# Row maxima of a masked attention turned before they are split, with another order on VectorE and other places for the projections

## The edit

The maxima of a group are transposed first, as 16 columns of full fp32 values (tile and head), and split afterwards: ScalarE writes the high rows, VectorE the low rows, both from the transposed result. The rows are put in place by eight DMAs a group instead of four, and `pick` selects its rows in the new order. The projections get other slots, the transposes of h come one slot earlier, each projection is issued in three pieces instead of four, and the order of VectorE's calls in a slot is another. The loop starts one slot earlier, and the setup of the v weights moves with it. What follows is the diff, shortened.

```diff
-    FIRST_SLOT = -12
+    FIRST_SLOT = -13
-    JOBS = ("k0", "q1", "k1", "v0", "v1", "o0", "o1", "q0")
-    JOB_OF = (1, 1, 1, 1, 1, -1, -1, 2)
-    H_AT = 4
+    JOBS = ("v0", "q1", "k1", "o0", "v1", "o1", "q0", "k0")
+    JOB_OF = (1, 1, 1, -1, 1, -1, 2, 2)
+    H_AT = 3
...
-        max_cols = [sb(f"max_cols{g}", [P, TT, P // (2 * TT), 2]) for g in range(DT)]
-        max_rows = [sb(f"max_rows{g}", [P, P]) for g in range(DT)]
+        max_rows = [sb(f"max_rows{g}", [TT * G, 2, P], fp32r) for g in range(DT)]
...
                 for t in range(TT):
                     block_t = slice(t * P, (t + 1) * P)
-                    rows = max_rows[g][t * P // TT:t * P // TT + 2 * G, :]
-                    sp.dma_start(stacks[g][MROW:KROWS, 0, :, block_t].bitcast(fp32),
-                                 rows.unsqueeze(1).to_broadcast([2 * G, G, P])).then_inc(max_stacked[g], 16)
+                    for part in range(2):
+                        rows = max_rows[g][t * G:(t + 1) * G, part, :].bitcast(fp32)
+                        to = MROW + part * G
+                        sp.dma_start(stacks[g][to:to + G, 0, :, block_t].bitcast(fp32),
+                                     rows.unsqueeze(1).to_broadcast([G, G, P])).then_inc(max_stacked[g], 16)
...
                 if has(b - 1):
                     store(b - 1, 0)
+                    store(b - 1, 1)
                 if has_group(2 * b + 2):
                     stack_maxima(2 * b + 2)
-                if has(b - 1):
-                    store(b - 1, 1)
...
-                wait(pe, max_lo_ready, n + 1)
+                wait(pe, max_taken, (n + 1) * TT * G)
                 guest(s, 1)
-                pe.transpose(ps_max[1][:, :P], max_cols[n % DT][:, :, :, :].rearrange("p t i c -> p (t i c)"),
+                pe.transpose(ps_max[1][:TT * G, :P], row_max[n % DT][:, :, :].rearrange("p t j -> p (t j)"),
                              ident[:, :]).then_inc(max_turned, 1)
...
-            QK_PASSES = ((0, 1), (2, 3), (4,), (5,))
-            V_PASSES = ((0, 1, 2, 3), (4, 5, 6, 7), (8, 9), (10, 11))
+            PARTS = 3
+            QK_PASSES = ((0, 1), (2, 3), (4, 5))
+            V_PASSES = ((0, 1, 2, 3), (4, 5, 6, 7), (8, 9, 10, 11))
+            O_PASSES = ((0, 1), (2,), (3,))
...
                 unit(s, 3)
-                job(s, 3)
...
-            def split_maxima(s):
-
-                n, t = divmod(s + MAX_AHEAD, TT)
-                if t != TT - 1 or not has_group(n):
-                    return
-                g = n % DT
-                wait(dve, consts_ready, 4)
-                wait(dve, max_taken, (n + 1) * TT * G)
-                wait(dve, max_turned, n - 1)
-                dve.tensor_copy(max_cols[g][:, :, :G, 0].bitcast(fp32r), row_max[g][:, :, :]).then_inc(max_hi_ready, 1)
+            def low_maxima(s):
+                n = group_maxima(s)
+                if n is None:
+                    return
+                rows = max_rows[n % DT]
                 wait(dve, max_hi_ready, n + 1)
-                dve.tensor_tensor(max_cols[g][:, :, :G, 1].bitcast(fp32r), row_max[g][:, :, :],
-                                  max_cols[g][:, :, :G, 0], ALU.subtract).then_inc(max_lo_ready, 1)
+                dve.tensor_tensor(rows[:, 1, :], ps_max[1][:TT * G, :P], rows[:, 0, :].bitcast(fp32),
+                                  ALU.subtract).then_inc(max_rows_ready, 1)
...
             for s in range(FIRST_SLOT, LAST_SLOT):
+                take_out(s)
                 maximum(s, 0)
-                maximum(s, 1)
-                if s == -8:
+                if s == -9:
                     dve.wait_ge(bias_ready, 1)
                 low_part(s)
-                take_out(s)
+                maximum(s, 1)
                 invert(s)
                 maximum(s, 2)
+                low_maxima(s)
+                low_h(s)
                 maximum(s, 3)
                 normalize(s)
-                low_h(s)
-                split_maxima(s)
                 layer_norm(s)
...
-                wait(act, max_stacked[n % DT], n // DT * 64)
-                act.activation(max_rows[n % DT][:, :], ps_max[1][:, :P], ACT.Copy).then_inc(max_rows_ready, 1)
+
+                wait(act, max_stacked[n % DT], n // DT * 128)
+                act.activation(max_rows[n % DT][:, 0, :], ps_max[1][:TT * G, :P], ACT.Copy).then_inc(max_hi_ready, 1)
...
-                if has(b) and b > 0 and f in (2, 3):
-                    norm(b, (2 * f - 4, 2 * f - 3))
+                if has(b) and b > 0 and f in (1, 2):
+                    norm(b, (2 * f - 2, 2 * f - 1))
```

More of the change, by code:

```diff
@@ L154, in gnn_attention @@
         max_hi_ready = sem("max_hi_ready")
-        max_lo_ready = sem("max_lo_ready")
         max_turned = sem("max_turned")
@@ L240, in _ @@
             sp.dma_start(adj_raw[:, :, :], adj.rearrange("(t p) k -> p t k", p=P)).then_inc(loaded["adj"], 16)
+            load_weight("v", Wv)
             load_weight("o", Wo)
@@ L244, in _ @@
             sp.dma_start(bo_row[:, :], bo.partition_broadcast(P)).then_inc(loaded["bo"], 16)
-            load_weight("v", Wv)
             sp.wait_ge(pick_ready, 3)
@@ L337, in _ @@
             pool.memset(ones[:, :], 1.0).then_inc(consts_ready, 1)
-            for g in range(DT):
-                pool.memset(max_cols[g][:, :, :, :], 0.0).then_inc(consts_ready, 1)
             pool.memset(pick[:, :, :], 0.0).then_inc(pick_ready, 1)
@@ L344, in _ @@
                 pool.affine_select(out=pick[:, :, :], in_=pick[:, :, :], compare_op=ALU.not_equal, fill=-1.0,
-                                   base=-i, pattern=[[-2, G], [0, P]], channel_multiplier=1).then_inc(pick_ready, 1)
+                                   base=-G * i, pattern=[[-1, G], [0, P]], channel_multiplier=1).then_inc(pick_ready, 1)
             pool.wait_ge(loaded["bv"], 16)
@@ L453, in unit @@
                     if j == 0:
-                        wait(pe, max_stacked[g], (b + 1) * 64)
+                        wait(pe, max_stacked[g], (b + 1) * 128)
                 if by_matrix(q):
@@ L507, in job @@
                             wait(pe, h_taken[d], b + 1)
-                        if s == -1:
-                            pe.wait_ge(c_ready, 1)
                     for i in QK_PASSES[part]:
@@ L517, in job @@
                         wait(pe, weights_ready, 3)
+                        for d in range(DT):
+                            wait(pe, h_taken[d], b + 1)
+                        if s == -4:
+                            pe.wait_ge(c_ready, 1)
                     for i in V_PASSES[part]:
@@ L526, in job @@
                         wait(pe, attn_ready, 2 * b + 2)
[L527 to L531, removed]
+                    for i in O_PASSES[part]:
+                        t, g = divmod(i, DT)
+                        rows = slice((2 * n + t) * P, (2 * n + t + 1) * P)
+                        mm = pe.matmul(ps_job[:, t * D:(t + 1) * D], attnT[b % 2][g][:, rows], w_raw["o"][:, g, :],
+                                       start=(g == 0), stop=(g == DT - 1))
+                if part == PARTS - 1:
                     mm.then_inc(job_done[j], 1)
             def value_bias():
-                pe.wait_ge(job_taken["v1"], 1)
+                pe.wait_ge(job_taken["k1"], 1)
                 pe.wait_ge(bv_wide_ready, 1)
@@ L572, in _ @@
                     turn_adj(3)
-                if s == -3:
+                if s == -5:
                     value_bias()
@@ L705, in _ @@
             for s in range(FIRST_SLOT, LAST_SLOT):
+                take_out(s)
                 maximum(s, 0)
-                maximum(s, 1)
-                if s == -8:
+                if s == -9:
                     dve.wait_ge(bias_ready, 1)
                 low_part(s)
-                take_out(s)
+                maximum(s, 1)
                 invert(s)
                 maximum(s, 2)
+                low_maxima(s)
+                low_h(s)
                 maximum(s, 3)
                 normalize(s)
-                low_h(s)
-                split_maxima(s)
                 layer_norm(s)
                 if s == -9:
+                    weight_low("v", 3)
+                if s == -8:
                     dve.wait_ge(loaded["adj"], 16)
@@ L723, in _ @@
                 if s == -5:
-                    weight_low("v", 3)
-                if s == -3:
                     dve.wait_ge(c_done, 1)
@@ L840, in _ @@
                                        scale=-MASK_UNIT).then_inc(maskT_ready, 1)
-                if s == -6:
+                if s == -10:
                     weight_high("v")
```

## The program it belongs to

```python
h = jnp.maximum(_layernorm(x, axis=-1), 0.0)          # x [16, 512, 256], eps 1e-5
q = (h @ Wq + bq).reshape(b, n, H, HD)                # H = 8, HD = 32
k = (h @ Wk + bk).reshape(b, n, H, HD)
v = (h @ Wv + bv).reshape(b, n, H, HD)
scores = jnp.einsum('bqhd,bkhd->bhqk', q, k) / jnp.sqrt(jnp.float32(HD))
scores = scores + (1.0 - adj)[None, None, :, :] * -1000000000.0   # adj [512, 512]
attn = jax.nn.softmax(scores, axis=-1)
out = jnp.einsum('bhqk,bkhd->bqhd', attn, v).reshape(b, n, d)
return x + (out @ Wo + bo)
```

## The kernel as it stood

| | before |
|---|---|
| time, median of 3 runs | 872.99 us (868.29 to 877.94) |
| profiled execution: time / span | 867.4 us / 865.4 us |
| mean granted TensorE clock | 0.933 |
| TensorE busy | 721.8 us (83%), 3805 matmuls |
| VectorE busy | 558.9 us (65%) |
| ScalarE busy | 553.5 us (64%) |
| GpSimd busy | 563.6 us (65%) |
| DMA | 80.82 MB, mean 93 GB/s |

### Profiler output for the unedited kernel

How to read it: one execution, slowest core, us unless ns; L and a number is a source line. 1 busy time by engine, 2 the same in 40 slices (tenths; PEclk the granted TensorE clock), 3 DMA queues, 4 the chain that set the end, 5 groups by cost and what they waited for, 6 DMA issues and landing times. The chain is left out here.

```text
span 865.4 us, 13066 instructions
## 1 busy us (share of the span) xinstructions
PE 721.8 (83%) x3805; PEld 405.9 (47%) x3805; DVE 558.9 (65%) x1479; ACT 553.5 (64%) x1000; POOL 563.6 (65%) x542
## 2 busy tenths in 40 slices
PE   5668888888888889888888888888888888889895
PEld 4435345444444545444454544445454444545342
DVE  3485666867567685667768566776766677666511
ACT  3338566676656667576766758676676767566671
POOL 2117685767667576686857668685766768566783
PEclk8699799999989999999999999999999999999897
DMA  5242324434223444324344442424444242343401
GB/s 158 78 96 65 94 49 113 110 101 126 71 82 77 111 112 101 111 56 109 80 113 111 101 116 60 116 63 113 110 102 125 68 114 62 76 111 89 113 15 61
DMA packets 64453, 80.82 MB, mean 93 GB/s; under 512 B 9216, under 2 KB 39296, under 8 KB 64384
## 3 DMA queue, kind: packets, MB, share of 16 engines
q1 hardware_dynamic: 64384, 79.99, 35.3%
HBM read 19.01 MB, written 8.39 MB: 32 GB/s over the span
## 5 line engine op out<-in xcount | busy, mean ns | idle before, releaser
L588 DVE CUSTOM_DVE_ANT_0 masked_out<-ps_max,mask 128x512 f32<-128x512 f32 x512 | 329.3, 683 | 205.7 <-PE ps_max L406 205.6
L748 ACT ACTIVATE probsT<-ps_prob 128x512 f32<-128x512 f32 x512 | 303.1, 592 | 244.5 <-PE ps_prob L464 236.4
L360 POOL TENSOR_TENSOR sums<-sums,probsT 128x512 f32<-128x512 f32 x256 | 323.2, 1281 | 83.8 <-ACT probsT L748 83.6
L464 PE MATMUL ps_prob<-stacks 104*128 104x512 f32 x512 | 236.2, 461 | 6.2 <-ACT ps_prob L759 6.2
L360 POOL TENSOR_TENSOR sums<-probsT 128x512 f32<-128x512 f32 x128 | 160.0, 1281 | 109.7 <-ACT probsT L748 109.6
L464 PEld LDWEIGHTS ps_prob<-stacks 104*128 104x128 f32 x512 | 102.9, 201 | 135.3 <-issue 111.3
L759 ACT ACTIVATE ps_prob<-maskT 128x512 f32<-128x512 f32 x255 | 153.5, 602 | 8.2
L428 PE MATMUL ps_attn<-probsT,v_sb 128*32 128x512 f32 x1024 | 139.0, 616 | 0.7 <-issue 0.7
L460 PE MATMUL ps_prob<-maskT,mask_diag 128*128 128x512 f32 x257 | 123.4, 480 | 0.2
L529 PE MATMUL ps_job<-wo_raw,attnT 128*128 128x256 f32 x256 | 91.4, 448 | 27.6 <-DVE y L623 24.9
L406 PE MATMUL ps_max<-parts 32*128 32x512 f32 x512 | 66.7, 508 | 11.6 <-DVE hT_lo L631 10.2
(11 more groups left out here) (76 smaller groups left out, 869.5 us busy)
## 6 DMA issues: line engine op xcount, KB each, us to landing
stacks<-parts SPq DMA_DIRECT2D x384, 128.0 KB, 2.8
y<-in_x_dram SPq DMA_DIRECT2D x16, 512.0 KB, 4.2
out_dram<-y SPq DMA_DIRECT2D x32, 256.0 KB, 2.1
x_in<-in_x_dram SPq DMA_DIRECT2D x15, 512.0 KB, 3.9
stacks<-max_rows SPq DMA_DIRECT2D x128, 16.0 KB
adj_raw<-in_adj_dram SPq DMA_DIRECT2D x1, 1024.0 KB, 7.8
x_in<-in_x_dram SPq DMA_DIRECT2D x4, 128.0 KB, 2.1
wq_raw<-in_L_gnn_Wq_dram SPq DMA_DIRECT2D x1, 256.0 KB, 3.5
```

What stands on the lines that cost most here:

```text
L360: pool.tensor_tensor(sums[g][:, j, :], first, probsT[k][:, j, :], ALU.add).then_inc(added, 1)
L464: pe.matmul(dst[:, :], stacks[g][:KROWS, 1, j, k * P:(k + 1) * P], stacks[g][:KROWS, 0, j, :], start=False, stop=True, skip_group_check=no ...
L588: dve.tensor_tensor_reduce(masked_out[j % 2][:, :], ps_max[j][:, :], mask[:, t, :], 1.0, -3e38, ALU.add, ALU.max, row_max[n % DT][:, t, j: ...
L748: act.activation(probsT[k][:, j, :], ps_prob[q % 2][:, :], ACT.Exp).then_inc(probs_ready, 1)
```

## Timing with the edit

The edit saved 8.1% of the run time.

The kernel with the change takes 804.05 us (median of 4 runs, 801.73 to 805.39), beside 875.47 us for the kernel before in runs on the same chips: ratio 0.9193, 95% interval 0.9127 to 0.9259. In the profiled executions the span went from 865.4 to 799.8 us.

A forecast was written before the change was run, and what follows sets the result against it. TensorE was taken as the bound; waits on the projection bank falling from 6.6 to about 2.5 us a batch give 4.1 x 16 = 66 us, less a third leaves 43: 873 - 43 = 830 us, range 802 to 862.

The forecast's parts named there:

- What bounds the kernel: TensorE, busy 86% from 400 to 500 us, idle almost wholly before projections' first pieces; waits 7.2 us a batch.
- The take-out of the output projection ahead of all maxima: On VectorE, ends about 1.37 us earlier; the wait before the second output projection falls from 1.75 to about 0.4 us.
- Splitting turned maxima is a side chain: Splitting row maxima after their transpose was taken to lie off the main path, TensorE's work nearly unchanged; no size given.
- The key projection's wait "should mostly go": TensorE's 1.8 us before a key projection mostly goes, the inversion's slot no longer following a query or key projection.
- The third handed back: A third of 66 us given back for ScalarE's load and the fourth maximum holding the next quad, leaving 43 us.

## Looking back

### Why the prediction was right in its direction and range, and what it missed

The main cause of the 71 us: in the kernel before, two tiny operations on VectorE, the split of a group's row maxima (16 elements a partition), took 0.57 + 1.20 us, by their end times because they waited for GpSimd's additions; they delayed the two maxima and, behind those, the operation that empties the projection bank, so that TensorE stood still up to 1.8 us (2.8 us once) and its clock then fell in part of the batches. The change takes this away in two ways, of which either one is nearly enough. The kernel before with only the new maxima (transposed first, split afterwards) took 819.9 us instead of 875; the same kernel with the two old operations added again, their results unused, took 873.1 us; the kernel before with only the new order on VectorE, the slow splits left in, took 820.0 us instead of 871. The remaining 16 us come from the parts together: in the finished kernel, putting the old maxima back costs 9 us, the old order on VectorE 7 us and the old slots of the projections 22.6 us. The forecast was 830 us, from 802 to 862; the direction held, 804.05 us lies 2 us inside the range, and the gain was 71 us where 43 had been forecast.

**What bounds the kernel: right.** The forecast read TensorE as the bound, with 7.2 us of waits a batch, nearly all for the one projection bank. After the change they are 4.4 us a batch, and 2.8 of the 4.75 us that a batch became shorter are such waits.

**The take-out of the output projection ahead of all maxima: right.** The wait before the second output projection, 1.75 us a batch, was to fall to 0.4; in the new kernel no wait for y, the tile that the output projections are added into, is left, but there a v projection and no longer the first output projection stands ahead of it. With VectorE's new order alone, the slots of the projections unchanged, it was 0.59 us, so the mechanism worked as forecast.

**"Splitting turned maxima is a side chain": wrong, the step of the mechanism that failed.** The maxima's way to their rows is a side chain, but their operations stood in VectorE's queue ahead of the bank. The new maxima alone gave 55 us. The forecast took 0.69 us maxima as the delay and did not look at the operations in front of them; the rows with 566 and 1202 ns for 16 elements a partition were in the trace before.

**The clock: a term left out, and what the sum missed.** In the kernel before, the wait of 1.69 us before a key projection ended at 473.81 us, and the granted clock fell to about half (1.2 GHz) at that time. Timeline of that stretch, then its windows (busy us, granted clock, DMA share, GB/s):

```profile
473.81 0.80 PE L514 MATMUL ps_job<-hT_hi,wk_hi 128*128 128x512 f32 x1 [1.69 <-DVE parts L612]
474.40 0.63 PE L514 MATMUL ps_job<-hT_lo,wk_hi 128*128 128x512 f32 x1
...
477.66 0.40 PE L464 MATMUL ps_prob<-stacks 104*128 104x512 f32 x1
```

```profile
467.00:473.60 6.60, 5.09 (x25) 1.00 0.37 92
473.60:477.00 3.40, 3.19 (x8) 0.53 0.00 0
477.00:480.00 3.00, 3.00 (x18) 0.97 0.09 16
```

The matmuls in the middle window start 0.43 us apart instead of 0.23. Slots 2 and 6 of the kernel before come in lengths of about 6.5 or 8.0 and 6.9 or 8.5 us; the longer ones hold such a stretch. Between 200 and 600 us this is 4% of the time, 2.0 us a batch, and the new kernel has almost none. With the new maxima alone the granted clock over these 400 us was 1.00, and with the two old operations added again it was 0.96. The forecast gave 43 us in all; with 2.0 x 16 = 32 us for the clock it would have been 75, beside 71 measured.

**The key projection's wait "should mostly go": wrong.** It was argued that this wait comes from the slot with the inversion, and that this slot would no longer follow a query or key projection. It no longer does, but the wait is for the projection issued in that slot. This is still q1, and its bank is emptied one slot later as before; the wait there is 1.22 us instead of 1.78, and 1.31 us now stand before the first output projection, behind the low part of k1. VectorE itself waits for ScalarE's high parts there (23.0 us in 400).

**The third handed back: the reasons held, its size came out by luck.** The forecast let the waits for the bank fall from 6.6 to 2.5 us a batch, 66 us in all, and gave back a third, because ScalarE would hold the low parts and the fourth maximum the quads. No run or row gave that third. The waits for the bank fell to 3.1 us a batch, all of them for low parts, and the quads do wait more: 10.8 us in 400 for row maxima, where there were 4.7 us behind the low half of h. With VectorE's old order put back, at 811.1 us, these waits of the quads were gone. Net, the waits gave 2.8 x 16 = 45 us, beside the 43 forecast.

**What stays open.** Three pieces instead of four were not run alone. With the projections back in their old slots, 0.6 us of the 1.4 us by which a batch was longer are listed waits and the rest agrees with the granted clock, 0.98 instead of 1.00; why the clock falls there, though TensorE waits no more in all than in the kernel before with the new maxima alone (5.0 and 5.1 us a batch), is open. One wait is longer there, the one before the second key projection, 1.39 us on average against 0.81. Nor was the wait for GpSimd changed by itself, by moving its additions; that it is such a wait rests on the times of the operations.

### What to carry to other kernels

Where a bank or buffer is released by an engine with a queue of its own, price everything in that queue ahead of the release, not only the large operations. An operation on a few elements that takes a microsecond is probably waiting for something: compare its end with the ends on other engines, and its length with that in a stretch where those are idle. When two parts of a change mend the same wait, each looks like most of the gain alone and like little on top of the other, so measure both, alone and taken out. And when TensorE stands still for over a microsecond several times, look at the granted clock behind those waits and count it as a term of its own.

### What the runs showed of the hardware

Two VectorE operations with only SBUF operands, on 128x16 elements, took 0.17 and 0.18 us with GpSimd idle. With its additions of 1.25 us under way they ended within 0.04 us of an addition's end: the subtraction after 1.20 us, the copy before it mostly after 0.80 or 0.19 us, as it began earlier or later in an addition (once after 1.27 us). Across 16 groups the subtraction took 1202 ns on average; with one input from PSUM, on 16x128 elements, it took 278 ns, beside GpSimd's operations too.

In the kernel before, nine stretches of half clock (1.2 GHz) began between 200 and 600 us, each between 0.9 us before and 1.1 us after the end of one of TensorE's waits of 1.7 to 2.8 us. Not every such wait had one: after the wait of 1.75 us that ended at 400.38 us the clock stayed at full speed (2.4 GHz). With the projections back in their old slots one began behind a wait of only 1.21 us, which ended at 308.13 us.
